# One B product in four formed time-major through TensorE transposes, and C rows broadcast by DMA, in a nine-layer selective-scan model

## What was changed

The fourth state of each body (TURNED) no longer has its product with B formed on VectorE. TensorE transposes du in chunks of 128 positions (turn), ScalarE keeps the transposed chunks in SBUF (keep_turn), scales them by B, which in this layout is one number for each partition (scale_turned), and TensorE transposes the scaled chunks back into the PSUM banks that held the factor exp(delta A) (turn_scaled); that factor goes to SBUF (a_side) for these three scans. The scans read the product from PSUM. C's rows are stored to DRAM once a layer and each is broadcast back to 128 partitions by a DMA from SyncE; row_c and copy_c are gone. The order of TensorE's instructions is new: the sums of a body's last two states are taken in the next body, that of the first state stands ahead of turn_scaled, y is added in a stage's last body, store_y follows the ninth exponential instead of the seventh, and the loop over bodies is unrolled.

```diff
@@ -48,6 +48,11 @@
 LAYER_G = IN_G + OUT_G + UP_G + DOWN_G
 TAIL_G = NH + DT * NH + CT * NH
 FREE_A, FREE_B, FREE_H, FREE_C = 3, 1, 4, 4
+TURNED = BODY - 1
+PLAIN = BODY - 1
+FREE_T, SLOTS_T = DT, 2
+TC = HALF // 128
+B_ROW, C_ROW = 32, 32 + N
 TAPS_V = 7
 CONV_V = TAPS_V + 1
 CONV_P = 1 + 2 * (8 - TAPS_V)
...
@@ -115,6 +121,9 @@
         conv_sum, conv_tmp = (hb[:, 2 * q:2 * q + 2, :, :].rearrange("p q d l -> p (q d l)").rearrange("p (d l) -> p d l", d=DT)
                               for q in range(2))
         crep = sb("crep", [128, 4, HALF])
+        bt = sb("bt", [128, K * NH * TC * N])
+        scaled = sb("scaled", [128, TC, DI])
+        a_side = sb("a_side", [128, SLOTS_T, HALF])
         u_e = sb("u_e", [128, DT, UC])
         u_w = sb("u_w", [128, DT, UC])
         u_l = sb("u_l", [128, DT, UC])
@@ -131,6 +140,10 @@
 
         def du(kh):
             return work[:, 3 * (kh % 2):3 * (kh % 2) + 3, HALF:L]
+
+        def du_turned(kh):
+
+            return xnr[:, (kh % 2) * TC * DI:(kh % 2 + 1) * TC * DI].rearrange("p (c d) -> p c d", c=TC)
 
         def seg(t, table, name):
             return t[:, table[name][0]:table[name][1]]
...
@@ -219,6 +235,22 @@
                     sp.sem_inc(space_seen, 1)
                     sp.dma_start(wout[:, :], w_out[bass.ds(l, 1)].rearrange("l p w -> (l p) w")).then_inc(wout_loaded, 16)
 
+                    for k in range(K):
+                        sp.wait_ge(hi_ready, it * (K * NH) + (k + 1) * NH)
+                        sp.sem_inc(space_seen, 1)
+                        sp.dma_start(c_rows[k], xd[C_ROW:C_ROW + N, k, :]).then_inc(c_stored, 16)
+                    sp.wait_ge(c_stored, 16 * (it + 1) * K)
+                    sp.sem_inc(space_seen, 1)
+                    for kh in range(KH):
+                        k, j = stage(kh)[:2]
+                        with sp.Fori(0, BODIES) as i:
+                            gb = it * BODIES_L + kh * BODIES + i
+                            for m in range(BODY):
+                                sp.wait_ge(hc_done, gb * BODY + m + 1)
+                                sp.sem_inc(space_seen, 1)
+                                sp.dma_start(crep[:, m, :], c_rows[k, bass.ds(i * BODY + m, 1), j * HALF:(j + 1) * HALF]
+                                             .to_broadcast([128, HALF])).then_inc(c_copied[m], 16)
+
                 sp.wait_ge(y_evac, ONE + (b + 1) * (depth * KH * DT))
                 sp.dma_start(wtail[:, 0:W_TAIL], w_tail).then_inc(tail_loaded, 16)
                 sp.wait_ge(out_ready, ONE + (b + 1) * (CT * NH))
...
@@ -308,71 +341,100 @@
                                   xd[DTS:DTS + R + 1, 0, 0:HALF], start=True, stop=True).then_inc(v_ready, 1)
                     pe.wait_ge(hi_ready, (it + 1) * (K * NH))
                     unit(1, 0)
-                    pe.wait_ge(u_relu, ONE + it * US + 1)
+                    for k in range(K):
+                        for c in range(NH * TC):
+                            at = (k * NH * TC + c) * N
+                            mm = pe.matmul(ps[:, A0, at:at + N], xd[B_ROW:B_ROW + N, k, c * 128:(c + 1) * 128],
+                                           ident[B_ROW:B_ROW + N, B_ROW:B_ROW + N], is_transpose=True,
+                                           start=at == 0, stop=k == K - 1 and c == NH * TC - 1, skip_group_check=True)
+                    mm.then_inc(bt_turned, 1)
                     pe.wait_ge(parts_ready, ONE + it * K + K)
 
-                    def row_b(kh, n, gn):
-                        pe.wait_ge(mult_done, gn + 1)
+                    def row_b(kh, n, gd):
+                        pe.wait_ge(mult_done, gd + 1)
                         pe.matmul(ps[:, BB, :], sel[:, bass.ds(n, 1), :].rearrange("p a m -> p (a m)"),
                                   parts[:, stage(kh)[0], stage(kh)[1] * HALF:(stage(kh)[1] + 1) * HALF],
                                   start=True, stop=True).then_inc(b_ready, 1)
 
-                    def row_c(kh, n, gn):
-                        pe.wait_ge(c_copied, ONE + gn)
-                        pe.matmul(ps[:, CB, :], sel[:, bass.ds(n + N, 1), :].rearrange("p a m -> p (a m)"),
-                                  parts[:, stage(kh)[0], stage(kh)[1] * HALF:(stage(kh)[1] + 1) * HALF],
-                                  start=True, stop=True).then_inc(c_ready, 1)
+                    def turn(bank, kh, c):
+
+                        for d in range(DT):
+                            mm = pe.matmul(ps[:, bank, d * 128:(d + 1) * 128], du(kh)[:, d, c * 128:(c + 1) * 128], ident,
+                                           is_transpose=True, start=d == 0, stop=d == DT - 1, skip_group_check=True)
+                        mm.then_inc(turned, 1)
+
+                    def turn_scaled(gb, d):
+
+                        s = TURNED * DT + d
+                        pe.wait_ge(scan_done, gb * STEPS + s + 1)
+                        for c in range(TC):
+                            if d == 0:
+                                pe.wait_ge(scaled_ready, gb * TC + c + 1)
+                            mm = pe.matmul(ps[:, A0 + s % FREE_A, c * 128:(c + 1) * 128], scaled[:, c, d * 128:(d + 1) * 128],
+                                           ident, is_transpose=True, start=c == 0, stop=c == TC - 1, skip_group_check=True)
+                        mm.then_inc(b_turned, 1)
+
+                    def accumulate(gb, m, start=False, stop=False):
+                        pe.wait_ge(hc_done, FREE_C + gb * BODY + m + 1)
+                        for d in range(DT):
+                            mm = pe.matmul(ps[:, Y0 + d, :], ident, hb[:, m, d, :], start=start, stop=stop)
+                        mm.then_inc(acc_done, 1)
 
                     def scan_body(kh, i, first, last):
-                        k, j, by_columns, _ = stage(kh)
                         gb = it * BODIES_L + kh * BODIES + i
                         gu = it * US + kh * BODIES + i
-
+                        follows = not first or kh > 0
+
+                        if first and kh > 0:
+                            pe.wait_ge(u_relu, ONE + it * US + min(kh * BODIES + 1, US))
+                            pe.wait_ge(du_ready, gu)
+                            turn(CB, kh, BODIES - 1)
+                        elif not first and kh + 1 < KH:
+                            pe.wait_ge(u_relu, ONE + gu + 1)
+                            pe.wait_ge(du_ready, gu)
+                            turn(CB, kh + 1, i - 1)
+                        row_b(kh, i * BODY + 1, gb * PLAIN + 1)
+                        if follows:
+                            accumulate(gb - 1, 2)
+                        row_b(kh, i * BODY + 2, gb * PLAIN + 2)
+                        if follows:
+                            accumulate(gb - 1, 3, stop=first)
+                        if last:
+                            _, j, by_columns, _ = stage(kh)
+                            pe.wait_ge(y_ready, it * DT + DT)
+                            pe.wait_ge(y_evac, ONE + it * (KH * DT) + kh * DT)
+                            for d in range(DT):
+                                pe.matmul(ps[:, Y0 + d, :], ident, walk(y[:, d, :], by_columns, j), start=False, stop=False)
+                        if first:
+                            pe.wait_ge(y_evac, ONE + it * (KH * DT) + kh * DT)
+                            if kh == 0:
+                                pe.wait_ge(turn_ready, it * BODIES_L + BODIES)
+                        accumulate(gb, 0, start=first)
+                        if not last:
+                            row_b(kh, (i + 1) * BODY, gb * PLAIN + 3)
+                        elif kh + 1 < KH:
+                            row_b(kh + 1, 0, gb * PLAIN + 3)
+                        turn_scaled(gb, 0)
                         on_kh, on_i = (kh + 2, 0) if last else (kh + 1, i + 1)
-                        for m in range(BODY):
-                            gn = gb * BODY + m
-
-                            def ahead(row, far):
-
-                                if last and m + far >= BODY:
-                                    if kh + 1 < KH:
-                                        row(kh + 1, m + far - BODY)
-                                else:
-                                    row(kh, i * BODY + m + far)
-                            ahead(lambda s, n: row_b(s, n, gn + 3), 3)
-                            if m == 1 and on_kh < KH:
-                                pe.wait_ge(u_relu, ONE + gu + 2)
-                            ahead(lambda s, n: row_c(s, n, gn + 4), 4)
-                            if first and m == 0:
-
-                                pe.wait_ge(y_ready, it * DT + DT)
-                                pe.wait_ge(y_evac, ONE + it * (KH * DT) + kh * DT)
-                                for d in range(DT):
-                                    pe.matmul(ps[:, Y0 + d, :], ident, walk(y[:, d, :], by_columns, j),
-                                              start=True, stop=False)
```

(147 more changed lines are left out.)

## The program it belongs to

```python
B, H, W, C = (4, 32, 32, 192)      # DEPTH = 9, DI = 384, N = 16, K = 4 directions
def step(h, inp):
    u_t, d_t, B_t, C_t = inp
    h = jnp.exp(d_t[..., None] * A) * h + (d_t * u_t)[..., None] * B_t[:, :, None, :]
    return (h, jnp.einsum('bkdn,bkn->bkd', h, C_t))
_, ys = lax.scan(step, h0, (uL, dL, BL, CL))     # over L = 1024 positions
...
ys = ssm_scan(xs, delta, A, Bs, Cs) + Ds[None, :, :, None] * xs
```

## The kernel as it stood

| what | value |
|---|---|
| median of 3 runs | 30950.04 us (30947.79 to 30962.04) |
| profiled execution, its own time | 30952.64 us |
| its span | 30950.8 us |
| VectorE busy | 27289.3 us (88%) |
| TensorE matmul busy | 24058.0 us (78%) |
| GpSimd busy | 21690.2 us (70%) |
| ScalarE busy | 17000.0 us (55%) |
| TensorE's granted clock, mean | 0.896 of full speed |

### Its profile

The page is one execution under the profiler, slowest core; times in us unless marked ns, Lnnn a source line. Parts: engine busy times, 40 slices in busy tenths (PEclk is TensorE's granted clock), DMA queues, the critical chain, the costliest instruction groups (busy, mean ns, idle before and its releaser), DMA issues.

```text
span 30950.8 us, 289333 instructions
## 1 busy us (share of the span) xinstructions
PE 24058.0 (78%) x54936; PEld 9683.2 (31%) x54936; DVE 27289.3 (88%) x21600; ACT 17000.0 (55%) x28340; POOL 21690.2 (70%) x11596
## 2 busy tenths in 40 slices
PE   7777777777777777777777777777777777777777
PEld 3333333333333333333333333333333333333333
DVE  9888888888988888888898888888889888888888
ACT  5555555555555555555555555555555555555555
POOL 7766666666776666666677666666667766666666
PEclk8999999989898898888888889899998888898999
DMA  0000000000000000000000000000000000000000
GB/s 9 6 6 6 6 6 6 6 5 5 6 5 6 6 6 6 6 6 5 2 8 6 6 6 6 6 6 6 5 2 8 6 6 6 6 6 6 6 5 2
DMA packets 18360, 172.86 MB, mean 6 GB/s; under 512 B 1952, under 2 KB 2080, under 8 KB 7200
## 3 DMA queue, kind: packets, MB, share of 16 engines
q1 hardware_dynamic: 17312, 160.46, 1.5%
HBM read 157.31 MB, written 3.15 MB: 5 GB/s over the span
## 4 chain that ended last, share of the span: by engine, by line
issue 35%; DVE 33%; PE 18%; ACT 6%; POOL 6%; DVEq 2%; ACTq 0%; POOLq 0%
DVE hb L773 17%; DVE hb L760 15%; PE ps L358 11%; PE ps L351 3%; ACT ps L583 2%; PE ps L296 2%; POOL hb L938 2%; POOL hb L971 1%; PE ps L322 1%; PE ps L316 1%; ACT crep L564 1%; ACT u_w L537 1%; DVEq L766 1%; POOL hb L949 1%; POOL work L954 1%
## 5 line engine op out<-in xcount | busy, mean ns | idle before, releaser
L971 POOL TENSOR_TENSOR hb<-hb,crep 128x1536 f32<-128x1536 f32 x4608 | 15869.4, 3448 | 2235.8 <-DVE hb L773 2037.4
L358 PE MATMUL ps<-hb,cst 128*128 128x512 f32 x27648 | 14241.1, 656 | 178.0 <-POOL hb L971 169.7
L583 ACT ACTIVATE ps<-work,a_neg 128x512 f32<-128x512 f32 x13824 | 9483.7, 687 | 4061.3 <-DVE hb L773 3976.9
L773 DVE TENSOR_TENSOR_SCAN hb<-ps,carry,hb 128x512 f32<-128x512 f32 x6912 | 8355.9, 1263 | 83.6 <-DVE hb L760 20.7
L760 DVE TENSOR_TENSOR hb<-work,ps 128x1536 f32<-128x1536 f32 x4608 | 7957.0, 1727 | 209.7 <-POOL work L954 155.3
L773 DVE TENSOR_TENSOR_SCAN hb<-ps,hb 128x512 f32<-128x512 f32 x6912 | 7936.5, 1202 | 19.8
L358 PEld LDWEIGHTS ps<-hb,cst 128*128 128x128 f32 x27648 | 5629.3, 209 | 5962.2 <-issue 5261.5
L316 PE MATMUL ps<-parts,sel 128*128 128x512 bf16 x4608 | 1839.5, 399 | 3970.3 <-DVE hb L760 3958.8
L564 ACT ACTIVATE crep<-ps 128x512 f32<-128x512 f32 x4608 | 2712.6, 589 | 2827.4 <-PE ps L322 2763.1
L938 POOL TENSOR_TENSOR hb<-xvp,win 128x1024 f32<-128x1024 f32 x216 | 562.0, 2621 | 3945.4 <-ACT xvp L481 3945.4
L316 PEld LDWEIGHTS ps<-parts,sel 128*128 128x128 bf16 (+1 forms) x4608 | 465.5, 101 | 7095.9 <-issue 3801.3
(11 more groups left out here) (119 smaller groups left out, 18668.9 us busy)
## 6 DMA issues: line engine op xcount, KB each, us to landing
wout<-w_out SPq DMA_DIRECT2D x36, 1641.0 KB, 7.1
wscan<-w_scan SPq DMA_DIRECT2D x36, 1638.0 KB, 6.7
win<-w_in SPq DMA_DIRECT2D x36, 785.0 KB, 4.3
x<-x_in SPq DMA_DIRECT2D x4, 768.0 KB, 5.7
out<-x SPq DMA_DIRECT2D x4, 768.0 KB, 4.3
wscan<-w_tail SPq DMA_DIRECT2D x4, 756.5 KB, 4.2
sel<-c_bf SPq DMA_DIRECT2D x1, 1024.0 KB, 5.6
cst<-c_f SPq DMA_DIRECT2D x1, 192.5 KB, 2.5
```

Of the source, the lines that this page charges most:

```text
L358: mm = pe.matmul(ps[:, Y0 + d, :], ident, hb[:, m, d, :], start=False, stop=last and m == BODY - 1)
L583: nc.scalar.activation(ps[:, A0 + s % FREE_A, :], delta(kh)[:, s % DT, :], ACT.Exp, scale=a_neg[:, bass.ds(k * N * DT + i * STEPS + s, 1)] ...
L773: dve.tensor_tensor_scan(h, a, h, first, ALU.mult, ALU.add).then_inc(scan_done, 1)
L971: pool.tensor_tensor(hb[:, nn, :, :], hb[:, nn, :, :], spread_c(crep, nn), ALU.mult)\
```

## Forecast, written ahead of the run

VectorE was taken to bound the scan: 30.95 - 1.99 (products removed) + 1.16 (first bodies) + 0.23 (last bodies) + 0.15 (turning du) = 30.50 ms. The range was 29,500 to 31,300 us.

## Timing with the edit

Change in run time: +1.9%.

The kernel got slower: 31535.6 us (31531.79 to 31544.86) against 30948.92 us, ratio 1.019, 95% interval 1.0175 to 1.0205. The profiled execution's span is 31543.0 us, 592 us more than before.

The account below looks back on a forecast made before the run.

Parts of the forecast that it names:

- VectorE bounds the scan, and the products taken off it are on the path: On VectorE, without idle time worth naming: one product in four leaves, saving 1.99 ms; a body could last 19.3 us.
- Where it would be given back: In TensorE's order: the tenth scan waits behind the first state's sum; 4.6 us per stage's first body, 1.16 ms.
- slower case: TensorE's clock falls waiting for banks: first bodies lose about 8 us, last ones 3, time 31.8 ms; chance of slower 0.24.
- turning du at a layer's start: Before a layer's first scan, turning du costs 4 us x 36 = 0.15 ms.
- GpSimd just follows; in mid-stage a slack of about 1 us remains: GpSimd's 2.2 ms of idle time, about 1.9 us a body, lets it keep up; mid-stage keeps about 1 us slack.
- Last bodies: In a stage's last body y is added ahead of the first state's sum: some 0.8 us each, 0.23 ms.

## Review

### Why the prediction was wrong

**The main cause.** The scan runs in stages of four bodies, a body in twelve scans, three for each of four states. The change forms the fourth state's product on TensorE, and the tenth scan, the first that needs it, waits for a turning back that stands in TensorE's queue behind the sum of the body's first state. In a stage's first body that sum waits for the PSUM banks that ScalarE's store_y empties of the previous stage's sums, and the change put store_y behind the ninth exponential instead of the seventh. With that one position put back and all else kept, the kernel took 30548.3 us against 30977.0 us before and 31535.6 us for the full change: 987 us and the sign of the result hang on it. The wait ahead of the tenth scan was 4.79 us on average in first bodies, and 1.01 us with store_y back. The forecast had charged most of this; what put the time 1.04 ms above the forecast follows step by step.

**VectorE bounds the scan, and the products taken off it are on the path: right.** VectorE's busy time fell by 1734 us. The forecast's 1.99 ms was the products' own time; but neighbouring instructions on VectorE overlap a little, by 1375 us in all in the trace before and 1175 us after, and the scans got 47 us longer, which together makes the difference. In a layer's last stage, where no delta and du of a next stage are worked out and little else waits, the second and third bodies went from 20.99 to 19.35 us, 1.64 us for a product of 1.73 us.

**Where it would be given back: right place, but the size came near by luck.** The forecast charged 4.6 us to each of the 252 first bodies that follow another stage: the banks free 15 us after the body's first product, a sum of 2.74 us and a turning back of about 1 us, so that the tenth scan would start near 19 us in place of 16.1 (2.9 us), and the rest, 1.7 us, for an eleventh scan held back by the next unit's matmuls (a unit is a piece of the next stage's delta and du). In the full change the banks were free at 14.9 us on average, as forecast. But in these bodies the tenth scan waited 5.29 us and started at 20.9 us, and the eleventh waited 0.11 us. With six matmuls added on TensorE while it waits, so that its clock stayed at the full level, the kernel took 31058.5 us and the tenth scan waited 3.11 us and started at 18.7 us. So the wait at full clock was nearly as forecast; 2.2 us of the 5.29 was the low clock, which the forecast had set aside for its slower case, and the 1.7 us for the eleventh scan were not there. The two errors nearly cancel: with 1.5 us for each of the 36 first bodies of a layer, the waits ahead of the turned scans (tenth to twelfth) came to 1.41 ms, where the forecast had 1.16 ms, and 0.15 ms for turning du at a layer's start. In the full change the clock granted was 1.00 while TensorE worked, 0.74 in a 7 us stretch in which it stood, and 0.59 in the sum after that, which took 4.58 us against 2.74 us at the full 2.4 GHz. The Trainium skill, in "TensorE: Matmul & The Clock Gate", section "What's actually happening", says the same of the engine: "the default state is throttled, and activity releases the throttle". This trace agrees (0.59 after the idle time, 1.00 again in the 4 us from 10088 us). One size inside was off too: store_y's copies were taken at 1.57 us, but where the stage ran along columns they took 2.79 us.

**"GpSimd just follows; in mid-stage a slack of about 1 us remains": the step that failed.** The forecast compared GpSimd's work with a body of 19.3 us and saw that it fits, which leaves the order of the instructions out. GpSimd's delta for the next unit is followed on ScalarE by its absolute value, and behind that in ScalarE's queue stands the body's twelfth exponential, for which VectorE's last scan waits. This loop held second and third bodies at 19.89 us, and so 0.47 ms of waits ahead of the turned scans fell on them where the forecast had none, the largest single term of the miss. (0.28 ms of it stood ahead of the twelfth scan and 0.17 ms ahead of the tenth; with store_y put back, which eased the tenth, the same bodies still took 19.89 us.) With the absolute value moved behind that exponential, and nothing else, these bodies took 19.40 and 18.93 us, 0.12 ms of their waits was left, and the kernel took 31286.5 us. The Trainium skill, in "TensorE: Matmul & The Clock Gate", section "Architectural detail: the array is 16× 32×32, not 1× 128×128", calls ScalarE's and VectorE's queues "strict FIFO". The trace agrees: in one body the exponential's buffer was free at about 10148.1 us, when the tenth scan had ended, yet it started at 10149.80 us, behind the absolute value, which stood 3.82 us for GpSimd, until 10149.41 us.

**Last bodies: right kind, half the size.** Adding y ahead of the first state's sum was put at 0.8 us a body, 0.23 ms; the waits there came to 1.68 us, 0.485 ms. When y's matmuls were moved behind the turning back, together with store_y put back and the absolute value behind the exponential, 0.01 ms of it was left.

**The sum, put right.** Forecast: 1.99 ms less for 1.54 ms of waits. Measured: 1.73 ms less for 2.37 ms of waits (first bodies 1.41, second and third 0.47, last 0.49). The 1.04 ms between 30500 and 31535.6 us are 0.26 of saving not made, 0.10 in first bodies, 0.25 in last ones and 0.47 in the others, 1.08 ms by the trace, less 0.05 ms of waits that went elsewhere. The slower case named had the clock right, but gave first bodies 8 us and last ones 3, where 5.4 and 1.7 were measured; and its terms add up to 32.0 ms, not to the 31.8 stated. The range ended at 31,300 us, below this case, though the forecast gave slower a chance of 0.24.

**These waits suffice for the sign; what else costs was not taken apart.** With store_y back, the absolute value behind the exponential and y's matmuls behind the turning back, the kernel took 29821.0 us, 0.9634 of before, and the waits ahead of the turned scans fell from 2372 to 305 us. That is 1.13 ms below the kernel before, where VectorE's shorter work would give 1.73 ms; beside the 305 us, 238 us more than before stand ahead of VectorE's products. Scans from PSUM, the unrolled loop, and C's rows by DMA (median 3.1 us from issue to landing, wanted a body later) stayed in all these runs; none was put back alone, so what each costs is not shown.

### What to carry to other kernels

Work moved off the busiest engine pays only if its new path is clear in every queue that it crosses: list, for each engine on the path, which instruction stands ahead in program order and what that one waits for, above all at the edges of a stage, where it may be the clearing of a buffer. Comparing the busy time of engines with the new period does not show this. Check a forecast term by its parts: here a wait of 4.6 us was near the mark because a low clock, left out of the sum, stood in for a wait that never came. When several engines hand a body's work round, look for an instruction that waits for a slow partner and has urgent work queued behind it; moving it one place opened the loop here: the kernel took 249 us less, though last bodies got 0.5 us longer.

### What the runs showed that was not expected

- ScalarE's copy of a 128x512 float32 bank to SBUF took 0.58 us (the shortest of 864) along rows and up to 1.10 us along columns, so that emptying three banks cost 1.55 or 2.79 us by the direction of the stage.
- Adding work made the kernel faster: six useless 128x512 float32 matmuls in each of 252 first bodies took the time from 31535.6 to 31058.5 us, by keeping TensorE at its full clock.
- A scan with its product in PSUM and its factor in SBUF took 1213 ns against 1204 ns for the other way round.
- Broadcasting C by DMA raised the traffic from 6 to 44 GB/s on average, and neither GpSimd's products (3448 ns before and after) nor VectorE's (1727 and 1728 ns) got longer.
